# A graph network kernel: list of long tiles in SBUF, store waits moved, last stores on ScalarE, early first loads of layer two

## The edit

The list has a default in every row and is copied, with its length, into one row of SBUF (a partition of `ev` that nothing else uses), 80 steps into layer one; all second-pass register loads read it there. In layer one's main loop the stores of the last six pairs are issued by ACT. SP waits for the main stores to land when it stores the first long tile, and no longer ahead of the second pass. SP issues the first loads of layer two (three pairs) at the end of layer one's program.

```diff
--- before.py
+++ after.py
@@ -62,6 +62,7 @@
 PRE = 8
 BESIDE = 4
 LIST_AT = 40
+LAST = 6


 class Turn:
@@ -210,6 +211,7 @@

         setup(nc, ctx, sb, sem, dict(locals()))
         long_tiles = LongTiles(nc, sb, sem, dict(locals()))
+        win_sems = [[sem(f"win_in{k}_{layer}") for k in range(S1)] for layer in range(2)]


         for layer, (node_rows, edge_rows, new_dram) in enumerate([(x, x, xmid), (xmid, sources[0], out)]):
@@ -242,7 +244,7 @@
     part = sb("part", [P, 2 * TC])
     bad = sb("bad", [P, 1])
     ok = v["ok"]
-    dflt = sb("dflt", [1, 4], I32)
+    dflt = sb("dflt", [LISTED // 32, 32, 4], I32)

     w_parts = sb("w_parts", [nf + 1, PARTS, wts["fc1_0"].shape[1]], BF16)
     b_parts = sb("b_parts", [1, PARTS, WN], BF16)
@@ -279,7 +281,7 @@
                 sp.dma_start(w[name][:, :], wts[name]).then_inc(s_w, 16)
             sp.dma_start(v["a_sb"][:, :], v["node_a"]).then_inc(s_w, 16)
             sp.wait_ge(s_iota, 5)
-            sp.dma_start(long_tab[0:1, :], dflt[:, :]).then_inc(s_list, 16)
+            sp.dma_start(long_tab.rearrange("(a b) c -> a b c", b=32), dflt[:, :, :]).then_inc(s_list, 16)
             for g in range(PARTS):
                 sp.wait_ge(s_cast, 2 * (g + 1))
                 sp.dma_start(ee_parts[g * nf:(g + 1) * nf, :].rearrange("f (p r) -> p f r", p=P), e_parts[:, g * nf:(g + 1) * nf, :]).then_inc(s_parts, 16)
@@ -317,9 +319,9 @@
             pool.iota(step_i[:, :], pattern=[[P, CHUNKS]], base=0, channel_multiplier=0).then_inc(s_iota, 1)
             pool.memset(neghalf[:, :], -0.5)
             pool.memset(zeros[:, :], 0.0)
-            pool.memset(dflt[:, 0:2], 0)
-            pool.memset(dflt[:, 2:3], 1)
-            pool.memset(dflt[:, 3:4], 0).then_inc(s_iota, 1)
+            pool.memset(dflt[:, :, 0:2], 0)
+            pool.memset(dflt[:, :, 2:3], 1)
+            pool.memset(dflt[:, :, 3:4], 0).then_inc(s_iota, 1)
             pool.memset(xn[:, :, :, D:XW], 0.0)
             pool.memset(xg[:, :, :, D:XW], 0.0)
             pool.memset(v["mv"][:, :, :, :, :], 0.0)
@@ -434,6 +436,8 @@
         self.s_vec, self.links, self.s_to_pe, self.s_from_pe = v["s_vec"], v["links"], v["s_to_pe"], v["s_from_pe"]
         self.s_rec = sem("s_rec")
         self.s_scat = sem("s_scat")
+        self.s_table = sem("s_table")
+        self.table = v["ev"][P - 1:P].rearrange("p s j k c -> p (s j k c)")[:, 0:4 * LISTED + 1].bitcast(I32)

     def vector(self, dve):
         count = self.links
@@ -489,9 +493,18 @@
                                 in_=self.rec_i[:, k, :], in_offset=None,
                                 bounds_check=LISTED - 1, oob_is_err=False).then_inc(self.s_scat, 16)

-    def listed(self, eng):
-        eng.wait_ge(self.s_list, 32)
-        eng.wait_ge(self.s_scat, 16 * TC)
+    def copy_list(self, sp):
+        sp.wait_ge(self.s_list, 32)
+        sp.wait_ge(self.s_scat, 16 * TC)
+        sp.dma_start(self.table[:, 0:4 * LISTED], self.long_tab.rearrange("a b -> (a b)").unsqueeze(0)).then_inc(self.s_table, 16)
+        sp.dma_start(self.table[:, 4 * LISTED:4 * LISTED + 1], self.long_num).then_inc(self.s_table, 16)
+
+    def count(self, eng):
+        eng.wait_ge(self.s_table, 32)
+        return eng.value_load(self.table[:, 4 * LISTED:4 * LISTED + 1], min_val=1, max_val=TILES)
+
+    def field(self, eng, f, k, low, high):
+        return eng.value_load(self.table[:, bass.ds(f * 4 + k, 1)], min_val=low, max_val=high)


 def one_layer(nc, ctx, layer, node_rows, edge_rows, new_dram, v):
@@ -538,7 +551,7 @@

         return sem(name) if first else None

-    win_in = [sem(f"win_in{k}_") for k in range(S1)]
+    win_in = v["win_sems"][layer]
     xn_in = [sem(f"xn_in{k}_") for k in range(S1)]
     xg_in = [sem(f"xg_in{k}_") for k in range(S1)]
     stored = [sem(f"stored{k}_") for k in range(S1)]
@@ -614,10 +627,9 @@

         q = eng.alloc_register(f"chunks_before{layer}")
         eng.reg_mov(q, 0)
-        long_tiles.listed(eng)
-        n_long = eng.value_load(long_num, min_val=1, max_val=TILES)
+        n_long = long_tiles.count(eng)
         with eng.Fori(0, n_long) as f:
-            n_chunks = eng.value_load(long_tab[bass.ds(f, 1), 2:3], min_val=1, max_val=CHUNKS)
+            n_chunks = long_tiles.field(eng, f, 2, 1, CHUNKS)
             record = load(f)
             with eng.Fori(0, n_chunks) as j:
                 before = eng.snap(q, min_val=0, max_val=TILES * CHUNKS)
@@ -626,6 +638,13 @@
             done = eng.snap(q, min_val=1, max_val=TILES * CHUNKS)
             finish(Turn(done + (NB - 1), f + NB, done - 1, RING, 0, 1, True), record, f)

+    def store_rows(eng, t):
+
+        eng.wait_ge(ev_ready, t.m + 1)
+        eng.dma_start(rows_of(new_dram, t), xo[0:NT, t.slot, :, 0:D]).then_inc(stored[t.slot], 16)
+        for k in range(2):
+            eng.dma_start(rows_of(sources[k], t), ev[0:NT, t.slot, :, k, :]).then_inc(stored[t.slot], 16)
+
     with nc.Block() as block:
         @block.sync
         def _(sp):
@@ -652,6 +671,8 @@
                 t = T(-AHEAD)
                 if (u := T(LIST_AT)) and first and u.n == 0:
                     long_tiles.sync(sp)
+                if (u := T(LIST_AT)) and first and u.n == LIST_AT:
+                    long_tiles.copy_list(sp)
                 if t:
                     if t.slot == 0:
                         k, c = divmod(t.n * PAIR, P)
@@ -666,25 +687,21 @@
                     hold(sp, base_added, t.freed_m(RING))
                     sp.dma_start(ev[0:NT, t.slot, :, 0, :], rows_of(node_rows, t)).then_inc(xn_in[t.slot], 16)
                     sp.dma_start(ev[0:NT, t.slot, :, 1, :], rows_of(sources[1], t)).then_inc(xn_in[t.slot], 16)
-                if (t := T(PRE + 1)) and first:
-                    sp.wait_ge(ev_ready, t.m + 1)
-                    sp.dma_start(rows_of(new_dram, t), xo[0:NT, t.slot, :, 0:D]).then_inc(stored[t.slot], 16)
-                    for k in range(2):
-                        sp.dma_start(rows_of(sources[k], t), ev[0:NT, t.slot, :, k, :]).then_inc(stored[t.slot], 16)
+                if (t := T(PRE + 1)) and first and t.n < NB - LAST:
+                    store_rows(sp, t)

             regs = [sp.alloc_register(f"first_edge{layer}_{k}") for k in range(RING * PAIR)]

-            run_steps(step, -AHEAD)
-            for k in range(RING):
-                sp.wait_ge(stored[k], per_store * len(range(k, NB, RING)))
+            if not first:
+                sp.load(regs, starts[0:1, 0:RING * PAIR])
+            run_steps(step, -AHEAD if first else 0)

             edge = sp.alloc_register(f"edge{layer}")

             def load(f):
-                tile = sp.value_load(long_tab[bass.ds(f, 1), 0:1], min_val=0, max_val=TILES - 1)
-                start = sp.value_load(long_tab[bass.ds(f, 1), 1:2], min_val=0, max_val=EP - P)
+                tile = long_tiles.field(sp, f, 0, 0, TILES - 1)
+                start = long_tiles.field(sp, f, 1, 0, EP - P)
                 sp.reg_mov(edge, start)
-                sp.wait_ge(sel_ready, NB)
                 sp.dma_start(base_i[:, :], long_tab[bass.ds(f, 1), 3:4].partition_broadcast(P)).then_inc(base_in, 16)
                 sp.dma_start(long_a[:, :], node_col[bass.ds(tile * NT, NT), :]).then_inc(base_in, 16)
                 if not first:
@@ -702,6 +719,8 @@
                     sp.dma_start(xn[0:NT, t.slot, 0, 0:D], node_rows[bass.ds(tile * NT, NT), :]).then_inc(xn_in[t.slot], 16)

             def finish(t, record, f):
+                for k in range(RING):
+                    sp.wait_ge(stored[k], per_store * len(range(k, NB, RING)))
                 sp.wait_ge(ev_ready if first else rows_ready, t.m + 1)
                 sp.dma_start(new_dram[bass.ds(record[0] * NT, NT), :], xo[0:NT, t.slot, 0, 0:cols]).then_inc(stored[RING], 16)
                 if first:
@@ -710,6 +729,13 @@
                 wait_apart(sp, stored[RING], f * per_store + per_store, passed)

             second_pass(sp, load, chunk, finish)
+            if first:
+                sp.load(regs, starts[0:1, 0:RING * PAIR])
+                for n in range(AHEAD):
+                    for j in range(PAIR):
+                        edge = sp.snap(regs[n * PAIR + j], min_val=0, max_val=EP - P)
+                        sp.dma_start(win[:, n, j, :], edge_rec[bass.ds(edge, P), :]).then_inc(v["win_sems"][1][n], 16)
+                        sp.dma_start(ee_sb[:, :, :, :].bitcast(F32)[0:v["ee"][1].shape[0], n, j, :], v["ee"][1][:, bass.ds(edge, P)]).then_inc(v["win_sems"][1][n], 16)

         @block.gpsimd
         def _(pool):
@@ -1103,6 +1129,8 @@
                     copy_xw(t)
                 if t := T(1):
                     hidden_act(t)
+                if (t := T(PRE)) and first and t.n >= NB - LAST:
+                    store_rows(act, t)
                 if (t := T(6)) and not first:
                     store(t)
```

## The computation

```python
h = maximum(layernorm(x), 0)
x = x + layer0(h, edge_attr_4, edge_attr_8, ...)
h = maximum(layernorm(x), 0)
x = x + layer1(h, node_vec1, src, dst, edge_attr_4, edge_attr_10, ...)
# a layer: w = radial MLP of the edge embedding; msg = w * (linear of h)[src] * edge harmonics;
# agg = segment_sum(msg, dst); out = agg @ W2 + h @ Wsc
# layer0 gates its output with silu and adds its input; layer1 scales by node_vec1
```

## The kernel as it stood

| | |
|---|---|
| median of 3 runs | 2590.62 us (2587.12 to 2591.22) |
| the profiled execution: time, span | 2591.2 us, 2589.5 us |
| PE busy | 2420.2 us (93%) |
| DVE, ACT, POOL busy | 2330.2, 1911.8, 1943.5 us |
| PE busy in 1000 to 1500 us | 486.32 us, granted clock 1.00 |
| PE busy in 1620 to 1680 us | 17.72 us, granted clock 0.50 |
| PE busy in 1680 to 2560 us | 877.42 us, granted clock 0.99 |
| PE busy in 2560 to 2590 us | 8.65 us, granted clock 0.56 |

### Its profile

How to read it: one execution, slowest core, us unless ns; L and a number is a source line. 1 busy time by engine, 2 the same in 40 slices (tenths; PEclk the granted TensorE clock), 3 DMA queues, 4 the chain that set the end, 5 groups by cost and what they waited for, 6 DMA issues and landing times. The chain is left out here.

```text
span 2589.5 us, 93272 instructions
## 1 busy us (share of the span) xinstructions
PE 2420.2 (93%) x27324; PEld 2323.0 (90%) x27324; DVE 2330.2 (90%) x10148; ACT 1911.8 (74%) x5024; POOL 1943.5 (75%) x2035
## 2 busy tenths in 40 slices
PE   1999999999999999999999999399999999999996
PEld 1999899999999999999999998299999999999996
DVE  6999899999999999999999997089999999999995
ACT  3899899999999999999999998144444444444442
POOL 4888888888888888888888885066666666666661
PEclk9999999999999999999999999599999999999998
DMA  4344444444444444444444442166666666666662
GB/s 137 97 119 120 109 120 119 119 119 119 119 119 119 119 117 122 119 119 120 120 117 122 118 120 80 30 158 166 167 170 164 171 165 162 164 162 163 167 163 71
DMA packets 616720, 334.73 MB, mean 129 GB/s; under 512 B 222729, under 2 KB 599801, under 8 KB 616217
## 3 DMA queue, kind: packets, MB, share of 16 engines
q1 hardware_dynamic: 514549, 212.97, 32.6%
q0 software_dynamic: 48736, 83.76, 13.9%
q10 hardware_dynamic: 52932, 32.04, 4.2%
HBM read 197.84 MB, written 130.67 MB: 127 GB/s over the span
## 5 line engine op out<-in xcount | busy, mean ns | idle before, releaser
L722 POOL DMA_INDIRECT xg<-in_x,win x501 | 733.2, 1463 | 171.6 <-issue 149.3
L722 POOL DMA_INDIRECT xg<-sources,win x501 | 555.2, 1108 | 357.1 <-issue 169.6
L1212 PE MATMUL out_ps<-w_out,aggT 128*100 128x64 f32 (+2 forms) x6012 | 621.9, 253 | 5.3 <-ACT aggT L1047 4.4
L1212 PEld LDWEIGHTS out_ps<-w_out,aggT 128*100 128x100 f32 x6012 | 594.3, 168 | 7.7 <-ACT aggT L1047 5.0
L1198 PE MATMUL agg_ps<-sel,msg 128*128 128x100 f32 x4512 | 575.2, 278 | 4.7 <-DVE msg L883 4.5
L1198 PEld LDWEIGHTS agg_ps<-sel,msg 128*128 128x128 f32 x4512 | 537.8, 193 | 6.3 <-DVE msg L883 6.1
L1047 ACT COPY aggT<-agg_ps 128x600 f32<-128x600 f32 x377 | 248.0, 658 | 125.9 <-PE agg_ps L1198 91.5
L1033 ACT COPY xw_sb<-xw_ps 128x192 f32<-128x192 f32 x251 | 80.0, 319 | 271.1 <-PE xw_ps L1186 270.0
L734 POOL TENSOR_TENSOR rs<-ve,neghalf 128x4 f32<-128x4 f32 x251 | 262.0, 1044 | 20.9
L1013 ACT ACTIVATE hn<-xn,nmr,rs 100x192 f32<-100x192 f32 x501 | 243.9, 535 | 37.6 <-DVE nmr L825 37.6
L1069 ACT ACTIVATE h<-xo,nmr,rs 100x192 f32<-100x192 f32 x501 | 247.0, 542 | 2.8 <-DVE nmr L931 2.8
(11 more groups left out here) (155 smaller groups left out, 5738.1 us busy)
## 6 DMA issues: line engine op xcount, KB each, us to landing
sources<-ev SPq DMA_DIRECT2D x500, 125.0 KB
xn<-in_x SPq DMA_DIRECT2D x250, 125.0 KB
xmid<-xo SPq DMA_DIRECT2D x250, 125.0 KB
ev<-xmid SPq DMA_DIRECT2D x250, 125.0 KB
ev<-sources SPq DMA_DIRECT2D x250, 125.0 KB
out<-xo ACTq DMA_DIRECT2D x250, 125.0 KB
win<-in_edge_rec SPq DMA_DIRECT2D x1002, 3.0 KB
ee_sb<-ee_parts SPq DMA_DIRECT2D x501, 18.0 KB
```

The costliest lines, as they stand in the source:

```text
L722: pool.indirect_dma_start(out=xg[:, t.slot, j, 0:D], out_offset=None, in_=edge_rows, in_offset=bass.IndirectOffsetOnAxis(ap=win[:, t.slot, ...
L1212: ins = pe.matmul(rows[0:NT, j, c0:c1], aggT[:, t.half, j, k, :], w[f"out{k}_"][:, :], start=fresh, stop=True, skip_group_check=not fresh)
```

## A guess before measuring

The 250-step main loops, bound by PE, were to keep their work. Gains of 19 us (end of layer one) and 15 (end of layer two), less 1 (handover), take 33 us off 2590.6: 2557 us, range 2550 to 2566.

## On the chip

The edit saved 1.2% of the run time.

The changed kernel takes 2557.53 us (median of 4 runs, 2556.39 to 2561.75) against 2590.92 us before: 33.4 us less, a ratio of 0.9878 with a 95% interval of 0.9866 to 0.9891. One of the four executions of the kernel before took 8357.88 us and is not in the ratio; the other three have a median of 2590.62 us. The profiled executions have spans of 2589.5 and 2554.4 us.

A forecast was written before the change was run, and what follows sets the result against it.

The forecast's parts named there:

- End of layer one: Layer one's end: the long tile's loads, gather and statistics run under the drain; hn near 1632.5 us, 19 us earlier.
- The cost of the stores on ACT: Layer one's drain: six stores on ACT, 1 us of delay, another 1.2 for the last store, 1 for register loads.
- End of layer two: Layer two's end: the long tile's loads directly follow the last main sums, making pw 15 us earlier.
- The 5.8 us: Layer two's end: pw follows the long tile's loads by 5.8 us, held slightly by PE's drain.
- Handover: Between layers: twelve early loads cost about 6 us, then save the first load's issue and landing; 1 us lost.
- The way to end slower: Main loops: register handling on SP and ACT lengthens each of 250 steps by 0.15 us, near 2597 us; slower 0.02.

## Looking back

### Why the prediction was right

Forecast were 2557 us (2550 to 2566); measured were 2557.53.

The main cause: the gain is the loads of the second pass (the long tiles, done again one at a time behind the 250 steps) moved from behind the drain at the end of each layer's main loop to under it. SP (SyncE), which issues them, no longer has the last stores of layer one or a wait for stores to land ahead of them. Before, SP began the long tile's transfers 12.0 us after the last main result of layer one and issued its edge load 15.7 us after the last sums of layer two; hn in layer one and pw in layer two, early steps of the long tile that need those loads, came 22.61 and 21.51 us behind those events. Now they come 3.33 and 7.21 us behind: 33.6 us less together, of 35.1 us between the two profiled executions and 33.4 between the medians. Nothing else in the program grew shorter by more than 1.8 us.

- End of layer one: forecast was an hn 19 us earlier, at 1632.5 us, since the tile's loads, gather and statistics would run under the drain (from the last main copy of aggT to the last main result) and hn would wait for ACT (ScalarE) alone. That is what happened: counted from the last main result it comes 19.3 us sooner (22.61 to 3.33 us). With everything changed but the last six stores, which SP carried again, hn came 15.61 us behind and the kernel took 2570.08 us. With everything changed but the waits for the stores, it came 17.46 us behind and the kernel took 2582.36 us. Both changes are needed there: SP issued the long tile's first transfer only behind what stood last in its program ahead of the second pass, a store (3.66 us behind it) or a wait for one (5.4 us behind the issue of the store).
- The cost of the stores on ACT was put too low. Forecast were 1 us of delay in the drain, 1.2 for the last store and 1 for register loads, 3.2 in all; measured were 1.3 in the drain (against the kernel with the stores on SP), 1.2 for the last store (1626.93 to 1628.16) and 1.9 from there to ACT's next work, 4.4 in all. That hn still came at 1630.26 in the profile, 21.6 us earlier than before and not 19, is luck as far as the forecast goes: the granted clock fell later in this execution, which was not foreseen, so the drain was 1.8 us shorter than before (20.38 against 22.19) instead of 1 us longer.
- End of layer two, 15 us forecast: 14.3 (21.51 to 7.21 us from the last sums to pw). Here the moved wait does it: with the wait back ahead of the second pass pw came 16.22 us behind. The 5.8 us that pw was to follow the edge load by, a little more through PE's drain, were 7.0, and not through PE: pw waits for the gather, which starts 4.4 us behind the edge load instead of 3.2 before. Three stores of layer two (0.38 MB) are moving at that time; that they hold up the edge load was not tested.
- The prediction named waits and register loads together as what held SP, and did not part them. The list in SBUF alone gave 9.3 us (2579.73 us); all the rest with the list left in DRAM gave 26.0 us (2563.01 us). On top of the rest the list is worth less than alone: alone it shortened the two ends by 4.8 and 4.7 us, with the rest by 1.7 and 1.5 us, since register loads that SP makes early are hidden and only ACT's pair is left in the way.
- Handover, 1 us of loss forecast: 1.3 between the profiles, and 1.4 against the kernel without the early loads. The reason was right: the twelve loads stand behind the wait for the long tile's stores and ahead of the end of the block, so PE starts 0.5 us behind the last of twelve issues, which take 6.07 us; without them it starts 3.1 us behind the first.
- The way to end slower, a main step longer by 0.15 us through register handling, didn't come: the main stretch of layer two is 877.97 us against 878.49, and that of layer one ends at 1606.55 us against 1607.06. (The time given for it, 2597 us, doesn't follow: 37 us added to the forecast of 2557 to 2558 is about 2595.)

### What to carry to other kernels

SP worked its program off in order: a wait or a store ahead of the long tile's loads held them, which put hn 15.6 to 17.5 us behind the last main result instead of 3.3. So a wait that only one late transfer needs belongs directly ahead of that transfer; before that, look which last duty keeps the issuing engine from the next phase, and give that duty to an engine that idles there. With the list in place and the early loads left out, the moved wait and the moved stores together were worth 24.4 us (2579.73 to 2555.37 us); the stores moved without the wait were worth nothing (2582.36 us, with the early loads). Loads "for the next phase" gain only what they overlap: here they were put behind the wait that they could have overlapped, and cost 1.4 us.

### What the runs showed of the hardware

A register load from the list in DRAM took 0.9 to 1.2 us longer than one from SBUF (4.9 us for SP's four, 10.80 against 5.88 us from its last store to its next transfer; 1.7 for ACT's two, 3.66 against 1.93 us), and SBUF loads are not free: SP took 3.4 to 3.7 us for four with the start of the loop over the list around them, ACT 1.9 us for two with the start of two loops.

TensorE's granted clock fell from 2.4 to 1.2 GHz in the drain of layer one either near 1611 to 1612 us or near 1617 us. Busy times by engine and granted clock (PEclk) in two stretches, of the kernel before:

```profile
core 0: us, PE busy (x) PEld busy (x) DVE busy (x) ACT busy (x) POOL busy (x), PEclk, DMA share, GB/s
1590.00:1611.00 21.00, 18.16 (x236) 17.06 (x234) 11.42 (x51) 15.64 (x38) 5.16 (x8) 1.00 0.21 58
1611.00:1618.00 7.00, 5.22 (x40) 4.86 (x39) 1.65 (x9) 2.46 (x6) 0.94 (x2) 0.53 0.20 57
```

The same two stretches of the changed kernel:

```profile
1590.00:1611.00 21.00, 17.77 (x231) 16.56 (x229) 11.50 (x50) 15.15 (x38) 5.46 (x8) 1.00 0.23 63
1611.00:1618.00 7.00, 3.89 (x51) 3.42 (x51) 2.53 (x12) 4.29 (x11) 1.59 (x4) 0.96 0.38 108
```

PE's work before 1611 us is the same to within 0.4 us of busy time, yet the clock is 0.53 in one and 0.96 in the other in the next 7 us. With the stores on SP the drain takes 22.18 us with the early fall (only the list moved to SBUF) and 19.10 with the late one (everything changed but the stores): 3.1 us, more than the stores themselves cost. The early fall showed in four of the seven profiles, with the stores on either engine: before, the list in SBUF alone, the list left in DRAM, and the waits put back. The three late ones are the changed kernel and those without the stores on ACT or without the early loads, that is, the kernels that have both the list in SBUF and the moved waits. With one profile of each, an effect of the change can't be excluded. Against a fixed effect speaks that executions of one kernel differ: with the list in SBUF alone, three had a mean granted clock of 0.981 and took 2579.73 to 2582.13 us, two had 0.983 and took 2578.13 and 2578.91. What decides between the moments was not tried.
